# A second PSUM bank for the attention values, and the scan's decay moved to SBUF

## The chip, the cores and the metric

The kernel runs on one core of a Trainium2 chip. The metric is the device time of one execution in microseconds (us), as the median of several runs. Three runs of the kernel before took 405.23, 405.54 and 407.77 us.

## What is computed

One transformer layer with two recurrent gates. `x` is 4 batches of 256 tokens of 256 channels.

```python
x = x + attention(bi_wkv(x, f, f, w1, u1, cond))        # 16 heads of width 16, softmax, output projection
x = x + moe(bi_wkv(x, f, f, w2, u2, cond))              # 64 experts, top 6 in 4 of 8 groups, plus a shared one

def bi_wkv(r, k, v, w, u, time_emb):
    tf = sigmoid(sum(time_emb))                          # one number for each batch
    decay = exp(-exp(w)) * (0.5 + 0.5 * tf)              # one number for each channel and batch
    ek, ekv = exp(min(k, 30)), exp(min(k, 30)) * v
    nf, df = forward scans:  a = a * decay + ekv,  b = b * decay + ek
    nb, db = the same scans, backward
    num, den = nf + nb - ekv + exp(u + k) * v, df + db - ek + exp(u + k)
    return sigmoid(r) * (num / max(den, 1e-8)) * (0.8 + 0.2 * tf)
```

## The kernel before, in words

Channels lie on the 128 partitions in two chunks (KC = 2), tokens along the free dimension. Every engine has its own instruction list, written out by hand; an engine executes its list in order, and semaphores alone order the engines among each other.

**Recurrent gate.** For each batch `b`, VectorE clips (`clips`, L698 to L705), ACT takes exponentials (`exponentials`, L485), POOL makes `ekv` (L403), two differences (L405) and two products (L408) in `products(b)`: five operations of 128x512, all read from SBUF. VectorE runs 16 scans per batch (`scans`, L722 to L740), each 128x256: eight forward and eight backward; `ek` ones and `ekv` ones, for the decays of both gates and both chunks. A scan has two tensor inputs: `decay`, one number for each partition repeated along the row by a step of zero, and `ek` or `ekv`. `decay` is written once (L718), before the first scan. POOL adds a term to the forward scans in four `sums` (L422); VectorE adds forward and backward (`num_den`, L752), ACT and POOL turn the division into logarithms (L491, L426, L495), and VectorE multiplies to `hid1` (L774), or `hid2` (L852) for the second gate. For batch 0 VectorE does the sums itself (L763).

The order on VectorE is: all of batch 0; then clips and scans of batch 1, with `split_qk(0, 0)` between the eighth and ninth scan and `split_qk(0, 1)` between the twelfth and thirteenth (L782: the low parts of q and k, from a PSUM bank); then, within the main loop over `b`, the scans of batch `b + 2` between the `maximum` calls (L806) of batch `b`: four, two, two, then backward six, `hidden2(b - 1)`, and two. POOL's order is `products`, `sums(0, 2)`, `add_logs2` (L430), `sums(2, 4)`, `split_hidden` (L434), `add_logs1` (L426) for each `b`.

**Attention.** q and k are projected by TensorE (L1128), split into high and low parts, stored to DRAM and loaded back as stacked rows in `q_st` and `k_st` (SP's queue, L312 and L325). TensorE makes scores (L1139), VectorE takes their maxima (L806), TensorE makes the shifted scores (L1158), and ACT the probabilities (`probabilities`, L521). `values(b, grp)` (L1162) multiplies the probabilities of four heads by their values: 16 matmuls with 128x32 weights into partitions 0 to 127 of one bank, and ACT copies that bank to `o_raw` (`evacuate_o`, L528). There are 16 such calls. ACT's list has `evacuate_o` calls between `log_den` (L491), `reciprocal1` (L495), `round_hidden` (L554), `gate_exp` and the probabilities.

**PSUM.** Eight banks of 512 numbers for each partition: 0 and 1 scores, 2 and 3 shifted scores, 4 the values' output (`bank_o`, L213), 5 `decay` (L94, 16 numbers), 6 and 7 the other jobs in turn. The expert loop uses 0 and 1 for the hidden layer, and 2 to 5 for its sums.

**Expert loop.** 68 units; in each TensorE does 12 matmuls of 128x512, ACT three conversions, VectorE three operations (L1057, L1052, L959) and POOL one square (L457). It has neither scans nor `values`.

Of the kernel before, what the change touches and what calls it, by code (L numbers as in the profile page):

```python
# [17 lines left out]
P = 128  # L18
B, S, C = 4, 256, 256
TOK = B * S  # L20
KC = C // P
# [27 lines left out]
ACT = mybir.ActivationFunctionType  # L49
# [7 lines left out]
def bass_adaln_attn_ffn(nc, xT, fT, cond, vecs, w_in, w_out, gate_w, bv, gate_bias, tiles, out):  # L57
# [5 lines left out]
    with ExitStack() as ctx:  # L63
        def sb(name, shape, dt=F32):
            return ctx.enter_context(nc.sbuf_tensor(name, shape, dt))

        def sem(name):
            return ctx.enter_context(nc.semaphore(name))

        ps = ctx.enter_context(nc.psum_tensor("ps", [P, 8, 512], F32))  # L70
# [20 lines left out]
        cfac = sb("cfac", [P, B])  # L91
        dexp = sb("dexp", [P, 2 * KC])
        dbase = sb("dbase", [P, 2 * KC])
        decay = ps[:, 5, 0:2 * KC * B].rearrange("p (n b) -> p n b", b=B)  # L94

        clip = sb("clip", [P, 4, KC, S])
        gkv = clip[:, 0:2]
# [12 lines left out]
        v_aug = sb("v_aug", [P, 2, QT, H, 32])  # L110
# [7 lines left out]
        o_raw = sb("o_raw", [P, 4, S])  # L118
# [69 lines left out]
        t_ready, prob_ready, pv_ready, o_raw_ready = sem("t_ready"), sem("prob_ready"), sem("pv_ready"), sem("o_raw_ready")  # L188
# [21 lines left out]
        def bank_t(n):  # L210
            return ps[:, 2 + n % 2, :].rearrange("p (t q) -> p t q", t=QT)

        def bank_o():  # L213
            return ps[:, 4, 0:S]


        jobs = [("q", 0), ("k", 0), ("v", 0)]
        for b in range(B):
            nxt, last = b + 1 < B, b > 0
# [247 lines left out]
        def _(sc):  # L467
            a = nc.scalar
# [54 lines left out]
            def evacuate_o(b, grp):  # L523
                sc.wait_ge(pv_ready, 4 * b + grp + 1)
                if b > 0:
                    n = job_no[("ot", b - 1, 1)]
                    sc.wait_ge(misc_full[n % 2], n // 2 + 1)
                a.activation(o_raw[:, grp], bank_o(), ACT.Copy).then_inc(o_raw_ready, 1)  # L528

            def evacuate_o_ch(b):  # L530
                job_wait(sc, ("oc", b))
# [70 lines left out]
            for b in range(B):  # L602
# [3 lines left out]
                if b > 0:  # L606
                    probabilities(b - 1, H - 1, H)
                    evacuate_o(b - 1, 2)
                    evacuate_o(b - 1, 3)
# [19 lines left out]
                if b + 2 < B:  # L629
                    log_den(b + 2)  # L630
                evacuate_o(b, 0)
                if b > 0:
                    round_hidden(b - 1)
# [36 lines left out]
            with sc.Fori(0, (UNITS - 2 - HEAD) // RING) as i:  # L670
                for k in range(RING):
                    n = RING * i + HEAD + k
# [441 lines left out]
        def _(pe):  # L1114
            mm = nc.tensor.matmul
# [45 lines left out]

            def values(b, grp):  # L1162

                if 4 * b + grp > 0:
                    pe.wait_ge(o_raw_ready, 4 * b + grp)
                pe.wait_ge(v_ready, QT * (b + 1))
                pe.wait_ge(prob_ready, H * b + 4 * grp + 4)
                for kt in range(QT):
                    for j in range(4):
                        h = 4 * grp + j  # L1170
                        last = mm(bank_o()[32 * j:32 * j + 32, :], v_aug[:, b % 2, kt, h, :],  # L1171
                                  prob[:, (H * b + h) % PRING, kt, :], start=(kt == 0), stop=(kt == QT - 1))
                last.then_inc(pv_ready, 1)

# [55 lines left out]
            def second_half(b):  # L1230

                for h in range(HB):
                    if b > 0:
                        shifted_scores(b - 1, HB + h)
                    if h + 2 < HB:
                        scores(b, h + 2)
                    if h == HB - 2:
                        turn_max(b, 0)
                        scores(b, HB)
                        scores(b, HB + 1)  # L1240
                if b > 0:
                    values(b - 1, 2)
                scores(b, HB + 2)
                scores(b, HB + 3)
                if b > 0:
                    values(b - 1, 3)
# [27 lines left out]
            for b in range(B):  # L1274
# [24 lines left out]
                shifted_scores(b, 6)  # L1299
                shifted_scores(b, 7)  # L1300
                values(b, 0)
                if b + 1 < B:
                    scores(b + 1, 0)
# [31 lines left out]
            with pe.Fori(0, (NT - HEAD) // RING) as i:  # L1335
                for k in range(RING):
                    n = RING * i + HEAD + k
# [10 lines left out]
            with pe.Fori(0, (NT - 2 - RING) // RING) as i:  # L1348
                for k in range(RING):
                    n = RING * i + NT + 2 + RING + k  # L1350
# [49 lines left out]
```

## Time and profile before

| | us |
|---|---|
| median of three runs | 405.54 |
| the profiled execution's own time | 407.77 |
| its span, first to last instruction | 405.9 |
| VectorE (DVE) busy | 322.0 |
| TensorE (PE) busy | 317.9 |
| ACT busy | 201.4 |
| POOL busy | 126.4 |

The profile records one execution. PE is TensorE, PEld its weight loads, DVE VectorE, ACT ScalarE, POOL GpSimd, SPq the queue that issues DMAs. Idle time in front of an instruction is given in brackets with the instruction that ended it. The recurrent gates and the attention take the span up to about 196 us, the expert loop the rest.

### The profile page before, as it was taken

The page shows a single profiled execution, that of the slowest core. Times are in us where ns is not written, and L with a number is a line of the kernel's source. Part 1 is how long each engine was busy: PE and PEld are TensorE (multiplying, and loading weights), DVE is VectorE, ACT ScalarE, POOL GpSimd, SP SyncE. Part 2 cuts the span into 40 slices and gives each one's busy share as a digit, 9 for nine tenths or more (in the row PEclk, how much of TensorE's full clock was granted, in tenths as well). Part 3 has the DMA queues.
Part 4 walks back from the last instruction along what each step waited for, and adds up shares of the span by engine and source line. Part 5 has one row for each costly group of instructions (what it writes and reads, how often), then busy time and mean ns, then how long its engine had stood idle before and what let it go on. Part 6 is the DMA issues. An engine that isn't in the chain of part 4 may idle for free.

```text
span 405.9 us, 6016 instructions
## 1 busy us (share of the span) xinstructions
PE 317.9 (78%) x1552; PEld 245.0 (60%) x1552; DVE 322.0 (79%) x625; ACT 201.4 (50%) x373; POOL 126.4 (31%) x116
## 2 busy tenths in 40 slices
PE   0042378378858887877897897999999999999994
PEld 0031256165737565555665675888888888888882
DVE  6989888966897475686567995888888988888883
ACT  4131406162625264366555564666666666666651
POOL 1519424162050001001222342334334334334331
PEclk9999559658965896896999998999999999999999
DMA  5965907801760176300543544556655566666531
GB/s 174 169 166 151 155 6 185 129 0 56 155 107 3 52 159 103 106 10 8 170 137 131 154 167 156 140 201 186 189 190 192 183 196 190 192 185 190 194 140 52
DMA packets 33055, 55.09 MB, mean 136 GB/s; under 512 B 5207, under 2 KB 13831, under 8 KB 32011
## 3 DMA queue, kind: packets, MB, share of 16 engines
q1 hardware_dynamic: 33034, 54.85, 50.4%
q8 instruction: 9, 0.15, 0.2%
q14 instruction: 12, 0.09, 0.1%
HBM read 47.55 MB, written 5.52 MB: 131 GB/s over the span
## 4 chain that ended last, share of the span: by engine, by line
PE 48%; DVE 13%; issue 3%; ACT 3%; DMA 2%; POOL 1%; DVEq 0%; SPq 0%; ACTq 0%
PE ps L1256 7%; PE ps L1258 7%; PE ps L1257 6%; PE ps L1267 6%; PE ps L1268 6%; PE ps L1269 6%; PE ps L1171 3%; DVE q_st L959 2%; DVE scan L1052 2%; DVE mx L806 2%; PE ps L1139 2%; DMA k_st<-qk_split 2%; DVE qk_lo L1057 1%; PE ps L1158 1%; PE ps L1128 1%
## 5 line engine op out<-in xcount | busy, mean ns | idle before, releaser
L457 POOL TENSOR_TENSOR scan<-scan 128x512 f32<-128x512 f32 x68 | 73.3, 1078 | 137.8 <-ACT scan L584 136.1
L1057 DVE TENSOR_TENSOR qk_lo<-scan,qk_hi 128x512 fp32r<-128x512 f32 x68 | 69.3, 1019 | 31.7 <-ACT qk_hi L591 31.7
L584 ACT ACTIVATE scan<-ps 128x512 f32<-128x512 f32 x68 | 40.7, 599 | 50.2 <-PE ps L1258 50.0
L1267 PE MATMUL ps<-qk_hi,k_st 128*128 128x512 f32 x136 | 54.5, 401 | 4.5 <-DVE qk_lo L1057 4.3
L1256 PE MATMUL ps<-hid_hi,k_st 128*128 128x512 f32 x136 | 54.6, 401 | 2.0 <-DVE q_st L959 2.0
L577 ACT ACTIVATE k_st<-clip 128x512 fp32r<-128x512 f32 x68 | 42.8, 631 | 24.8 <-PE ps L1269 24.8
L1139 PE MATMUL ps<-k_st,q_st 96*128 96x256 f32 x128 | 34.8, 395 | 25.9 <-DMA k_st<-qk_split 22.6
L1258 PE MATMUL ps<-hid_hi,q_st 128*128 128x512 f32 x136 | 54.1, 398 | 0.0
L1257 PE MATMUL ps<-hid_lo,k_st 128*128 128x512 f32 x136 | 53.9, 396 | 0.0
L1268 PE MATMUL ps<-qk_lo,k_st 128*128 128x512 f32 x136 | 53.5, 393 | 0.0
L1269 PE MATMUL ps<-qk_hi,q_st 128*128 128x512 f32 x136 | 53.5, 393 | 0.0
L806 DVE TENSOR_REDUCE mx<-ps 128x2 f32<-128x512 f32 x64 | 42.3, 682 | 13.9 <-PE ps L1139 12.6
L959 DVE TENSOR_TENSOR q_st<-clip,k_st 128x512 fp32r<-128x512 f32 x68 | 48.6, 716 | 2.2 <-ACT k_st L577 2.2
L521 ACT ACTIVATE prob<-ps 128x512 f32<-128x512 f32 x64 | 36.5, 593 | 22.8 <-PE ps L1158 22.1
L1139 PEld LDWEIGHTS ps<-k_st,q_st 96*128 96x128 f32 x128 | 26.2, 268 | 33.6 <-DMA k_st<-qk_split 13.1
L1052 DVE TENSOR_TENSOR scan<-scan,ex 128x512 f32<-128x512 f32 x68 | 46.1, 678 | 0.2 <-DVE o_tok L826 0.2
L591 ACT ACTIVATE qk_hi<-scan 128x512 fp32r<-128x512 f32 x68 | 42.5, 624 | 2.8 <-DVE scan L1052 2.6
L1158 PE MATMUL ps<-q_st,k_st 98*128 98x256 f32 x128 | 33.3, 357 | 7.7 <-ACT prob L521 7.5
L1128 PE MATMUL ps<-hid,wi 128*128 128x256 f32 x64 | 18.2, 437 | 25.9 <-DVE hid L774 25.9
L1267 PEld LDWEIGHTS ps<-qk_hi,k_st 128*128 128x128 f32 x136 | 25.6, 188 | 14.5 <-DVE qk_lo L1057 8.2
L1158 PEld LDWEIGHTS ps<-q_st,k_st 98*128 98x128 f32 x128 | 24.2, 230 | 14.0 <-ACT prob L521 9.5
L1128 PEld LDWEIGHTS ps<-hid,wi 128*128 128x128 f32 x64 | 13.8, 225 | 29.3 <-issue 27.1
(118 smaller groups left out, 461.8 us busy)
## 6 DMA issues: line engine op xcount, KB each, us to landing
clip<-in_tiles SPq DMA_DIRECT2D x68, 256.0 KB, 3.0
ex<-gates SPq DMA_DIRECT2D x136, 128.0 KB, 2.9
q_st<-qk_split SPq DMA_DIRECT2D x16, 256.0 KB, 4.8
k_st<-qk_split SPq DMA_DIRECT2D x32, 128.0 KB, 5.6
qk_split<-qk_hi SPq DMA_DIRECT2D x8, 256.0 KB, 2.2
qk_split<-qk_lo SPq DMA_DIRECT2D x8, 256.0 KB, 2.2
f_sb<-in_fT SPq DMA_DIRECT2D x4, 256.0 KB, 10.5
x_sb<-in_xT SPq DMA_DIRECT2D x4, 256.0 KB, 9.7
```

What stands on the lines that cost most here:

```text
L457: g.tensor_tensor(sq[:, k], relu[:, k], relu[:, k], ALU.mult).then_inc(sq_ready, 1)
L959: TT(t_lo[:, k], raw[:, k], t_hi[:, k].bitcast(F32), ALU.subtract).then_inc(t_lo_ready, 1)
L1052: TT(act[:, k], sq[:, k], spread[:, s], ALU.mult).then_inc(act_ready, 1)
L1057: TT(act_lo[:, k], act[:, k], act_hi[:, k].bitcast(F32), ALU.subtract).then_inc(act_lo_ready, 1)
L1139: last = mm(bank_s(n)[:, qt], q_st[0:MAXROW, slot(b, h // HB), h % HB, qt * P:(qt + 1) * P], k_st[0:MAXROW, slot(b, h // HB), h % HB, :], ...
L1158: last = mm(bank_t(n)[:, kt], k_st[0:MAXROW + 2, slot(b, h // HB), h % HB, kt * P:(kt + 1) * P], q_st[0:MAXROW + 2, slot(b, h // HB), h % ...
L1256: mm(bank_h(k), w_hi, x_hi, start=(c == 0), stop=False)
L1257: mm(bank_h(k), w_hi, x_lo, start=False, stop=False)
L1258: last = mm(bank_h(k), w_lo, x_hi, start=False, stop=(c == KC - 1))
L1267: mm(acc, w_hi, act_hi[:, k], start=first, stop=False, skip_group_check=True)
L1268: mm(acc, w_hi, act_lo[:, k], start=False, stop=False, skip_group_check=True)
L1269: last = mm(acc, w_lo, act_hi[:, k], start=False, stop=final, skip_group_check=True)
```

## The change

`decay` becomes an SBUF tensor of the same shape. Bank 5, free by that, becomes a second bank for the values: calls of `values` alternate between banks 4 and 5, and a call waits for the copy of the call before the last in place of the last.

```diff
-        decay = ps[:, 5, 0:2 * KC * B].rearrange("p (n b) -> p n b", b=B)
+        decay = sb("decay", [P, 2 * KC, B])
...
-        def bank_o():
-            return ps[:, 4, 0:S]
+        def bank_o(n):
+            return ps[:, 4 + n % 2, 0:S]
...
-                a.activation(o_raw[:, grp], bank_o(), ACT.Copy).then_inc(o_raw_ready, 1)
+                a.activation(o_raw[:, grp], bank_o(4 * b + grp), ACT.Copy).then_inc(o_raw_ready, 1)
...
-                if 4 * b + grp > 0:
-                    pe.wait_ge(o_raw_ready, 4 * b + grp)
+                if 4 * b + grp > 1:
+                    pe.wait_ge(o_raw_ready, 4 * b + grp - 1)
...
-                        last = mm(bank_o()[32 * j:32 * j + 32, :], v_aug[:, b % 2, kt, h, :],
+                        last = mm(bank_o(4 * b + grp)[32 * j:32 * j + 32, :], v_aug[:, b % 2, kt, h, :],
```

## Rows read from the trace of the kernel before

**Rows 1.** The page: span, and TensorE's granted clock in 40 slices of 10.15 us.
```profile
span 405.9 us, 6016 instructions
...
PEclk9999559658965896896999998999999999999999
```

**Rows 2.** The waits of TensorE: us in total, times, longest.
```profile
PE ps L1128 <- DVE hid L774: 25.9, 1, 25.9
PE ps L1139 <- DMA k_st<-qk_split: 22.6, 4, 11.0
...
PE ps L1171 <- ACT o_raw L528: 2.6, 3, 1.6
```

**Rows 3.** Groups of one line: count, then shortest/median/longest ns.
```profile
L738 DVE TENSOR_TENSOR_SCAN scan<-ps,ex x32: 660/662/691, 8.7 to 112.7; 128x256 f32<-128x256 f32 x32
...
L1057 DVE TENSOR_TENSOR qk_lo<-scan,qk_hi x68: 671/1112/1232, 200.9 to 399.4; 128x512 fp32r<-128x512 f32 x68
...
L1052 DVE TENSOR_TENSOR scan<-scan,ex x68: 675/678/692, 198.9 to 398.0; 128x512 f32<-128x512 f32 x68
...
L1063 DVE TENSOR_TENSOR f_sb<-ps,x_sb 128x512 f32<-128x512 f32 x4 | 2.6, 680 | 1.7 <-PE ps L1269 1.7
```

**Rows 4.** Windows (us, busy and count of PE PEld DVE ACT POOL); stage B's timeline.
```profile
8.70:16.00 7.30, 0.00 (x0) 0.00 (x0) 7.26 (x13) 2.12 (x4) 6.17 (x5) 1.00 1.12 181
28.30:37.30 9.00, 5.18 (x20) 3.82 (x18) 8.75 (x16) 3.64 (x8) 7.95 (x7) 1.00 0.26 87
...
36.35 0.85 DVE L782 SCALAR_TENSOR_TENSOR qk_lo<-ps,vec,qk_hi 128x256 fp32r<-128x256 f32 x2
...
47.02 1.20 PE L1139 MATMUL ps<-k_st,q_st 96*128 96x256 f32 x4 [10.99 <-DMA k_st<-qk_split]
```

**Rows 5.** Timeline: VectorE with two SBUF operands, beside POOL and alone.
```profile
25.04 0.75 DVE L774 SCALAR_TENSOR_TENSOR hid<-num,cfac,den 128x512 f32<-128x512 f32 x1 [0.70 <-ACT den L495]
...
77.14 2.36 DVE L752 TENSOR_TENSOR num<-scan 128x512 f32<-128x512 f32 x2
...
77.62 1.33 POOL L426 TENSOR_TENSOR den<-den,ex 128x512 f32<-128x512 f32 x1 [6.82 <-ACT den L491]
...
86.74 2.96 POOL L408 TENSOR_TENSOR clip<-ex,f_sb 128x512 f32<-128x512 f32 x2
87.36 1.22 DVE L774 SCALAR_TENSOR_TENSOR hid<-num,cfac,den 128x512 f32<-128x512 f32 x1
...
118.60 1.28 DVE L752 TENSOR_TENSOR num<-scan 128x512 f32<-128x512 f32 x2
```

**Rows 6.** Timeline of stage C (main loop, b = 0).
```profile
60.61 2.50 POOL L422 TENSOR_TENSOR scan<-scan,ex 128x512 f32<-128x512 f32 x2 [7.21 <-DVE scan L738]
...
62.29 0.88 DVE L782 SCALAR_TENSOR_TENSOR qk_lo<-ps,vec,qk_hi 128x256 fp32r<-128x256 f32 x2 [0.66 <-ACT qk_hi L505]
...
81.87 0.80 PE L1139 MATMUL ps<-k_st,q_st 96*128 96x256 f32 x2 [1.34 <-DVE mx L806]
```

**Rows 7.** Timeline of stage D (main loop, b = 1).
```profile
98.60 0.87 DVE L782 SCALAR_TENSOR_TENSOR qk_lo<-ps,vec,qk_hi 128x256 fp32r<-128x256 f32 x2 [0.68 <-ACT qk_hi L505]
...
110.92 2.43 DVE L738 TENSOR_TENSOR_SCAN scan<-ps,ex 128x256 f32<-128x256 f32 x4
...
112.59 2.50 POOL L422 TENSOR_TENSOR scan<-scan,clip 128x512 f32<-128x512 f32 x2
...
114.43 1.21 DVE L852 SCALAR_TENSOR_TENSOR hid<-num,cfac,den 128x512 f32<-128x512 f32 x1
```

**Rows 8.** Timeline: `values` calls that wait, and what comes behind the first of them.
```profile
119.33 1.94 PE L1171 MATMUL ps<-prob,v_aug 128*32 128x256 f32 x16 [1.60 <-ACT o_raw L528]
...
122.41 0.63 ACT L495 ACTIVATE den<-den 128x512 f32<-128x512 f32 x1 [2.44 <-POOL den L426]
...
123.85 0.80 PE L1158 MATMUL ps<-q_st,k_st 98*128 98x256 f32 x2 [0.57 <-ACT prob L521]
...
193.99 1.07 PE L1171 MATMUL ps<-prob,v_aug 128*32 128x256 f32 x16 [0.50 <-ACT o_raw L528]
```

## The prediction

> **What bounds the kernel now.** I read the page first, then the waits, the groups of instructions, and the timeline around the two things the diff touches.
>
> The page gives the profiled execution a span of 405.9 us [rows 1]. VectorE is busy for four fifths of it, but that is an average over two parts. From about 196 us on the expert loop runs, without a scan and without a `values` call, so the diff can act only before that. There the waits [rows 2] are long and few: TensorE waits 25.9 us for the first `hid1` (VectorE, line 774), and 22.6 us in four pieces for a `k_st` load. Against these, all TensorE waits for ACT's `o_raw`, which a second bank could take away, come to 2.6 us in three pieces. That is the most the visible purpose of the edit can be worth, 0.6% of the time.
>
> So the edit that comes along with it decides: `decay` leaves PSUM bank 5 for SBUF. It is an operand of all 64 scans. The timeline of the first two stages [rows 4] shows VectorE without a hole there: 7.26 us busy of 7.30, and 8.75 of 9.00. POOL works beside it for 6.17 us (5 operations) and 7.95 us (7 operations). VectorE is what sets when `hid1(0)`, `split_qk` and through it the `k_st` load happen; each microsecond that a scan loses there is a microsecond of the kernel.
>
> **What two SBUF operands cost beside POOL.** A scan now reads one operand from PSUM and one from SBUF. Its 32 executions of one kind take 660 to 691 ns [rows 3], although many run beside POOL (7 POOL operations inside the second stretch of [rows 4]): POOL does not hold it up. VectorE operations with both operands in SBUF are another matter [rows 5]. Two `num` additions take 1.28 us when POOL is quiet (118.60), and 2.36 us when POOL's `den` addition starts at 77.62, inside the first of them: 1.08 us more, nearly a whole POOL operation (1.33 us). At 87.36 `hid1` arrives inside the first of two POOL products and takes 1.22 us, where the one at 25.04 takes 0.75; the two products take 2.96 us, where such a pair takes 2.50 [rows 6]. Each waits for the other's instruction to end, and the waiting one goes next. In the expert loop it is the same: line 1057, issued while POOL squares, takes 1112 ns, and line 1052, of the same size but issued when POOL has ended, 678 ns [rows 3].
>
> After the change a scan has both operands in SBUF. No row shows a scan of that kind, so its price is bounded from both sides: nothing, if a scan does not compete (then also no gain: 128x512 with one PSUM operand takes 680 ns on line 1063, with two SBUF operands 678 on line 1052 [rows 3], 0.002 us each, 0.1 us over 64 scans); or 1.08 us for each POOL operation that falls among scans, up to that operation's full 1.27 us. I take 1.08, the row it is nearest to: a two-operand stream with POOL arriving in the middle.
>
> The Trainium skill ("SBUF — State Buffer", section "Who interferes with whom") says that a VectorE instruction with two SBUF inputs contends with a GpSimd instruction that reads SBUF, one with at most one SBUF input does not, and that the holder keeps the shared port for the whole instruction. The rows above show this for additions and products; no row shows it for a scan. By that rule the change costs the sum below; without it, it costs nothing.
>
> The Trainium skill ("VectorE: DVE Perf Modes", section "The TRN2 errata — SBUF-src ops pay a fixed extra latency per instruction") prices a PSUM source at 120 cycles and an SBUF source at 58, at 0.96 GHz: an estimate of 65 ns less for each scan, 4.1 us over 64. The pair 680 and 678 ns speaks against it here.
>
> **The sum, stage by stage.** A scan starts every 0.59 us (4 in 2.43 us [rows 7], the last lasting 0.66).
>
> *Stage A, batch 0, 8.7 to 16 us.* Twelve scans stand in a row and five POOL operations (`products(0)`) beside them [rows 4]. POOL asks during the second scan and then always has the next one ready, as VectorE has. They take turns: five scans each wait for one POOL operation, 5 x 1.08 = 5.4 us. The first addition behind them met POOL's last 0.1 us and no longer does. Net +5.3 us on `hid1(0)`, for which TensorE is waiting [rows 2].
>
> *Stage B, batch 1, 28.3 to 40.4 us.* Twelve scans come ahead of `split_qk(0,"k")` at 36.35, whose low part must be stored before the `k_st` load that lets TensorE start at 47.02 [rows 4]. POOL has nine operations (five `products`, four `sums`; seven of them are in the window of the row). Six go between the scans before the first `split_qk`; the seventh runs under that `split_qk`, which has a PSUM operand and does not compete, and delays the next scan by 0.1; two more go between the next scans. Net 8 x 1.08 + 0.1 = +8.8 us. What hid POOL until now was that a scan with `decay` in PSUM needs nothing of POOL's. Behind `split_qk` come four scans that now meet no POOL operation, so that part does not change, and both VectorE's next work (`maximum`) and the load arrive 8.8 us later.
>
> *Stage C, main loop b = 0, scans of batch 2.* The first POOL sum [rows 6] asks during the third scan, and the fourth waits 1.08 us; VectorE idled 0.66 us behind these scans for ACT's `qk_hi` [rows 6], so 0.4 is left. The third sum reaches into the seventh scan (+0.25) and the fourth into the first backward scan (+0.1). All this goes to TensorE, which at 81.87 waits 1.34 us for VectorE's `mx` [rows 6]: about +0.8 us.
>
> *Stage D, b = 1, scans of batch 3.* Again one sum among the first four scans, less 0.68 us idle: +0.4 [rows 7]. The six backward scans from 110.92 meet three POOL operations (the log sum, two sums; the last two are the 2.50 us at 112.59): +3.24. The `hid2` behind them took 1.21 us since it waited for the last of the sums; the sums are now past, -0.5. Net +3.1 us.
>
> *Stages b = 2 and 3 and the expert loop* have no scan: 0.
>
> *The second bank.* Three waits [rows 8]. The first, near 78 us, is the 0.5 that the other two leave of the 2.6 in [rows 2]; TensorE then waits for `mx` until 81.87 in any case [rows 6]: 0. At 119.33 it is 1.60 us, the largest. What TensorE waits for behind it is a probability, at 123.85: ACT does these in order behind `reciprocal1` at 122.41, which waited for POOL's `den`. ACT's order is not changed, so starting `values` 1.6 us earlier only makes the wait at 123.85 longer: 0. At 193.99, ahead of the expert loop, 0.50 us is on the path: -0.5 us. If all three came out in full it would be -2.6.
>
> Sum: 5.3 + 8.8 + 0.8 + 3.1 - 0.5 = +17.5 us. The profiled execution took 407.77 us, with 405.9 of span and 1.9 around it, so it would become 425.3. It is the highest of the three runs; the same step from their median, 405.54, gives 423.0 us, 4.3% slower.
>
> **Rivals.**
>
> 1. *A scan does not take the port that POOL needs* and only the bank counts. For it: no row has such a scan, and a scan uses each operand at half the pace of an addition. Against it: everything with two SBUF operands in [rows 3, 5] waits. Then 405.54 - 0.5 = 405.0 us, or 402.9 with all 2.6. This is the side on which it isn't slower. It decides in stage A already: scans beside `products(0)` would still take 0.66 us.
>
> 2. *Each turn costs the whole POOL operation, 1.27 us*, because nothing of its start overlaps the other's end: 6.2 + 10.3 + 1.0 + 3.9 - 0.5 = +20.9, 426.4 us. TensorE's clock can add to this: the page has two slices at the lower level (1.2 GHz) behind its long idle time from 36 to 47 us [rows 1], and longer idle times could prolong such stretches. Sixteen `values` matmuls take 1.94 us at that level and 1.07 at the upper one [rows 8]; three such groups' worth on the path is 2.6 us, hence 429.
>
> 3. *The later stages absorb their share*, since DMA (part of the 22.6 us in [rows 2] falls there) or ACT, not VectorE, ends last there: only A and B count, 14.1 - 0.5, 419.1 us, or 417.0 with the full 2.6 for the bank.
>
> **How the numbers follow.** A forecast of turns at 1.08: chance 0.62. Rival 2: 0.16. Rival 3: 0.12. Rival 1: 0.10. The range from 417 to 429 holds the first three with their bounds and leaves rival 1 out. The measurement tells a change from none at about 1%, 4 us: slower takes the first three, 0.90; same has nearly all of rival 1, 0.09; faster 0.01.
>
> **What would show each step.** Right: the scans' group, now `scan<-decay,...`, with a mean near 0.9 to 1.0 us (18.9 us of waits over 64: 0.67 + 0.30) and a maximum near 1.75, while its minimum stays near 0.66; POOL operations in stages A and B longer or apart by a scan; the first `hid1` at 30.3 instead of 25.04; the first scores at about 61 instead of 47.0; the expert loop unchanged and starting about 17.5 us later; no wait of `values` for the preceding `o_raw`. Wrong: a maximum of the scans below 0.75 us (rival 1), a first `hid1` that is not later, or shifts of A and B that are there at 61 us and gone at 196.

## The result, and the profile after

The changed kernel took 420.51 us (median of 4 runs, 419.2 to 427.56) where the kernel before, beside it, took 406.37. The ratio is 1.0336, with a 95% interval from 1.0283 to 1.039: some 13.7 us slower. The forecast was 423.0, in a range from 417 to 429. All ratios of this document leave out executions in a slower state of the chip, here the one of 427.56 us, so a ratio need not be that of the medians, which lie 14.1 us apart here. The profiled execution took 422.82 us, with a span of 421.0.

The page of the changed kernel, to be read against [rows 1] and the small table ahead: VectorE is busy for 18.1 us more and POOL for 6.7 us more, though neither has an instruction more. A digit of `PEclk` is TensorE's granted clock in tenths of full speed (2.4 GHz); 5 is its lower level, 1.2 GHz.

```profile
span 421.0 us, 6016 instructions
...
PE 320.3 (76%) x1552; PEld 246.8 (59%) x1552; DVE 340.1 (81%) x625; ACT 201.3 (48%) x373; POOL 133.1 (32%) x116
...
PEclk9999655976895589889599999999999999999999
```

The scans' line (count, then shortest, median and longest in ns), and the same two groups with busy us and mean ns, against [rows 3] and, in the last two lines, the groups of the kernel before (`scan<-ps`):

```profile
L738 DVE TENSOR_TENSOR_SCAN scan<-decay,ex x32: 658/697/1710, 8.8 to 129.0; 128x256 f32<-128x256 f32 x32
L738 DVE TENSOR_TENSOR_SCAN scan<-decay,ekv x32: 658/666/1682, 18.6 to 133.0; 128x256 f32<-128x256 f32 x32
...
L738 DVE TENSOR_TENSOR_SCAN scan<-decay,ex 128x256 f32<-128x256 f32 x32 | 33.8, 1118 | 2.0 <-ACT ex L485 1.6
L738 DVE TENSOR_TENSOR_SCAN scan<-decay,ekv 128x256 f32<-128x256 f32 x32 | 23.9, 800 | 0.4 <-DVE qk_lo L782 0.2
...
L738 DVE TENSOR_TENSOR_SCAN scan<-ps,ex 128x256 f32<-128x256 f32 x32 | 19.3, 668 | 2.0 <-ACT ex L485 1.6
L738 DVE TENSOR_TENSOR_SCAN scan<-ps,ekv 128x256 f32<-128x256 f32 x32 | 19.6, 667 | 0.4 <-DVE qk_lo L782 0.2
```

The shortest scan of the first kind takes 658 ns, where it took 660 before, so an SBUF `decay` costs nothing by itself. The longest is 1710: 0.66 us for the scan, and the 1.27 us of one POOL operation less a little overlap. The two groups are busy for 57.7 us, where they were 38.9 before; that is all of VectorE's growth. (Busy time counts an overlap of two scans once, so it is less than count times mean.)

Stages A and B in the timeline (start us, duration, engine, line, instruction, count), against [rows 4] and [rows 5]. The first line is the kernel before, the others are the changed kernel:

```profile
8.74 4.75 DVE L738 TENSOR_TENSOR_SCAN scan<-ps,ex 128x256 f32<-128x256 f32 x8 [0.77 <-ACT ex L485]
...
8.76 9.89 DVE L738 TENSOR_TENSOR_SCAN scan<-decay,ex 128x256 f32<-128x256 f32 x8 [0.77 <-ACT ex L485]
...
11.07 3.25 POOL L405 TENSOR_TENSOR ex<-ex 128x512 f32<-128x512 f32 x2
14.29 3.24 POOL L408 TENSOR_TENSOR clip<-ex,f_sb 128x512 f32<-128x512 f32 x2
...
30.08 0.75 DVE L774 SCALAR_TENSOR_TENSOR hid<-num,cfac,den 128x512 f32<-128x512 f32 x1 [0.70 <-ACT den L495]
...
33.35 4.50 DVE L738 TENSOR_TENSOR_SCAN scan<-decay,ex 128x256 f32<-128x256 f32 x4 [0.79 <-ACT ex L485]
37.76 6.49 DVE L738 TENSOR_TENSOR_SCAN scan<-decay,ekv 128x256 f32<-128x256 f32 x4
44.17 0.84 DVE L782 SCALAR_TENSOR_TENSOR qk_lo<-ps,vec,qk_hi 128x256 fp32r<-128x256 f32 x2
45.16 4.50 DVE L738 TENSOR_TENSOR_SCAN scan<-decay,ex 128x256 f32<-128x256 f32 x4
49.58 0.84 DVE L782 SCALAR_TENSOR_TENSOR qk_lo<-ps,vec,qk_hi 128x256 fp32r<-128x256 f32 x2
...
60.16 1.19 PE L1139 MATMUL ps<-k_st,q_st 96*128 96x256 f32 x4 [11.56 <-DMA k_st<-qk_split]
```

The first `hid1` starts 5.0 us later (30.08 against 25.04 in [rows 5]), the second `split_qk` 13.2 (49.58 against 36.35), the first scores 13.1 (60.16 against 47.02). POOL's pairs take 3.25 us in place of 2.5: it waits for scans as scans wait for it. A scan that waits for one POOL operation is called a turn. Four scans took 2.43 us before ([rows 4] hold only the counts, [rows 7] such a row); here the fours read 4.50, 6.49 and 4.50, with two, four and two turns in them. The eight turns cost 8.2 us, 1.02 each.

Stages C and D, against [rows 6] and [rows 7]. The last line is the kernel before, the one ahead of it the same `mx` in the changed kernel:

```profile
72.43 3.46 DVE L738 TENSOR_TENSOR_SCAN scan<-decay,ex 128x256 f32<-128x256 f32 x4
76.19 0.88 DVE L782 SCALAR_TENSOR_TENSOR qk_lo<-ps,vec,qk_hi 128x256 fp32r<-128x256 f32 x2 [0.30 <-ACT qk_hi L505]
...
125.21 5.50 DVE L738 TENSOR_TENSOR_SCAN scan<-decay,ex 128x256 f32<-128x256 f32 x4
...
131.80 0.72 DVE L852 SCALAR_TENSOR_TENSOR hid<-num,cfac,den 128x512 f32<-128x512 f32 x1
...
136.68 0.68 DVE L806 TENSOR_REDUCE mx<-ps 128x2 f32<-128x512 f32 x1
...
119.80 0.68 DVE L806 TENSOR_REDUCE mx<-ps 128x2 f32<-128x512 f32 x1
```

In C one turn (3.46 against 2.43) is partly taken up by idle time, as 0.30 us of wait is left of 0.66. In D three turns make 5.50 of 2.43, and the `hid2` behind them, free of POOL now, takes 0.72 in place of 1.21.

### The profile page after: what moved, and what is told of

It is laid out like the page before. It is cut to its first block, busy times and chain, and to the rows that moved or that the text cites. A ratio compares the mean times of both kernels' runs of the same rounds, so it can differ in the third digit from the quotient of the medians.

```text
span 421.0 us, 6016 instructions
## 1 busy us (share of the span) xinstructions
PE 320.3 (76%) x1552; PEld 246.8 (59%) x1552; DVE 340.1 (81%) x625; ACT 201.3 (48%) x373; POOL 133.1 (32%) x116
## 4 chain that ended last, share of the span: by engine, by line
PE 46%; DVE 12%; issue 3%; ACT 3%; DMA 2%; POOL 1%; DVEq 0%; SPq 0%; ACTq 0%
PE ps L1256 6%; PE ps L1258 6%; PE ps L1267 6%; PE ps L1257 6%; PE ps L1268 6%; PE ps L1269 6%; PE ps L1171 3%; DVE q_st L959 2%; DVE scan L1052 2%; DVE mx L806 2%; PE ps L1139 1%; DMA k_st<-qk_split 1%; PE ps L1158 1%; DVE qk_lo L1057 1%; PE ps L1128 1%
## 5 line engine op out<-in xcount | busy, mean ns | idle before, releaser
L1128 PE MATMUL ps<-hid,wi 128*128 128x256 f32 x64 | 19.9, 470 | 31.0 <-DVE hid L774 31.0
L738 DVE TENSOR_TENSOR_SCAN scan<-decay,ex 128x256 f32<-128x256 f32 x32 | 33.8, 1118 | 2.0 <-ACT ex L485 1.6
L1128 PEld LDWEIGHTS ps<-hid,wi 128*128 128x128 f32 x64 | 14.9, 244 | 34.3 <-issue 31.8
```

## The experiments

All times are medians; each ratio is to the kernel before in the same set of runs.

### The parts alone: e1 and e2

e1 is the kernel before with `decay` alone changed:

```diff
-        decay = ps[:, 5, 0:2 * KC * B].rearrange("p (n b) -> p n b", b=B)
+        decay = sb("decay", [P, 2 * KC, B])
```

> decay in SBUF, one bank for the values as before. Theory (scans and POOL take turns; the second bank is worth almost nothing): scans up to about 1.7 us where POOL works, the first hid1 at 30.1 us, split_qk(0,1) at 49.6, time about 14 to 15 us above the kernel before, within 1.5 us of the changed kernel. Rival (the second bank costs or gains several us): this run differs from the changed kernel by more than 2 us.

Measured: 423.85 us, ratio 1.0414 (1.0351 to 1.0476). The longest scan is 1711 ns, the first `hid1` at 30.09, the second `split_qk` at 49.59. The slowdown is that of `decay`. Against the changed kernel it came out 3.3 us higher, where the theory allowed 1.5 and the rival, a second bank that is worth several us, asked for more than 2: on this mark the rival had it, though the two ran in different sets and the intervals of their ratios overlap. e7 and e8 below ask about that.

e2 is the second bank without the cost. The scans have all been done before the ninth `values` call, so bank 5 can hold `decay` first and values later. The edit is to the changed kernel:

```diff
-        decay = sb("decay", [P, 2 * KC, B])
+        decay = ps[:, 5, 0:2 * KC * B].rearrange("p (n b) -> p n b", b=B)
...
         def bank_o(n):
-            return ps[:, 4 + n % 2, 0:S]
+            return ps[:, 4 + (n % 2 if n >= 8 else 0), 0:S]
...
-                if 4 * b + grp > 1:
-                    pe.wait_ge(o_raw_ready, 4 * b + grp - 1)
+                n = 4 * b + grp
+                if n > 0:
+                    pe.wait_ge(o_raw_ready, n if n <= 8 else n - 1)
```

> decay stays in PSUM bank 5 until the last scan has been done; from the ninth values call on (b = 2) calls alternate between banks 4 and 5. Theory: scans stay at 0.66 us, the wait of 0.5 us ahead of the expert loop is gone, time 0.5 us under the kernel before at most, not distinguishable (within 1%). Rival (the slowdown has to do with the second bank): it shows up here, 3 us or more above the kernel before.

Measured: 404.42 us, ratio 0.9952 (0.9887 to 1.0017), scans at 657 to 691 ns. The bank does not slow the kernel.

### Is it POOL's reading? e3 and e4

Both replace six of POOL's lines by fills of the same tiles with a constant, e3 in the changed kernel, e4 in the kernel before. Both leave out the gates' real values. One of the six:

```diff
-                g.tensor_tensor(ekv[:], ex[:, 0], f, ALU.mult).then_inc(pool_pre, 1)
+                g.memset(ekv[:], 1.0).then_inc(pool_pre, 1)
```

> The changed kernel, but POOL's ekv, differences, products, sums and log sums are fills of the same tiles with a constant: POOL writes the same 128x512 tiles and reads nothing; waits and signals unchanged. Left out: the gates' real values. Theory (the scan's second SBUF input competes with POOL's reading): all scans at 0.66 us, the first hid1 at about 25 us, the time within 1% of the same fills in the kernel before (e4). Rival (a scan with decay in SBUF is slow whatever POOL does, or POOL's writes count too): scans above 0.75 us somewhere and 5 us or more above e4.

> The kernel before with the same fills in place of POOL's work (left out: the gates' real values); control for e3. Theory: as POOL's work isn't on the path of the kernel before, except in the ACT and POOL chain behind the log sums, 401 to 406 us. Rival (POOL's reads already cost the kernel before much): below 400 us.

Measured: 401.08 us (ratio 0.9875, 0.9814 to 0.9936) and 402.02 us (0.9889, 0.9845 to 0.9933). The scans of e3, with `decay` in SBUF:

```profile
L738 DVE TENSOR_TENSOR_SCAN scan<-decay,ex x32: 662/667/693, 8.8 to 110.9; 128x256 f32<-128x256 f32 x32
L738 DVE TENSOR_TENSOR_SCAN scan<-decay,ekv x32: 662/668/692, 13.4 to 113.9; 128x256 f32<-128x256 f32 x32
```

and its stage A:

```profile
8.77 4.77 DVE L738 TENSOR_TENSOR_SCAN scan<-decay,ex 128x256 f32<-128x256 f32 x8 [0.77 <-ACT ex L485]
9.82 0.52 POOL L403 MEMSET ekv<- 128x512 f32 x1 [7.46 <-ACT ex L485]
10.29 0.98 POOL L405 MEMSET ex<- 128x512 f32 x2
```

POOL writes the same tiles in the midst of the scans, and not one scan is longer than 693 ns. (`split_hidden` still reads, but first at 117.59 us, behind the last scan.) Where `decay` moves, the second bank comes with it and POOL reads nothing beside the scans, the two kernels lie 0.9 us apart, with intervals that overlap; where POOL reads, 13.7 us. So two things are needed for the cost, an SBUF `decay` and a reading POOL. A fill is also shorter (0.52 us against 1.27), so what e4 gains on the kernel before doesn't measure POOL's reading alone. Yet it isn't because the fills are short that the scans of e3 don't wait: a scan that waited for a fill of 0.52 us, less the 0.24 by which a turn is cheaper than POOL's operation of 1.27, would take an estimated 0.94 us.

### Where on the path: e5

In the changed kernel, `decay` stays in bank 5 for batches 0 and 1 and is copied to SBUF for batches 2 and 3, with the second bank from the start:

```diff
-        decay = sb("decay", [P, 2 * KC, B])
+        decay = ps[:, 5, 0:2 * KC * B].rearrange("p (n b) -> p n b", b=B)
+        decay_sb = sb("decay_sb", [P, 2 * KC, B])
...
+            def keep_decay():
+                dve.wait_ge(decay_ready, 2 * KC)
+                v.tensor_scalar(decay_sb[:], decay, 1.0, None, ALU.mult).then_inc(decay_ready, 1)
...
+                table = decay if b < 2 else decay_sb
```

> The changed kernel, but decay is in PSUM bank 5 for the scans of batches 0 and 1 and is copied to SBUF (one more VectorE operation, 0.2 us) for those of batches 2 and 3; the second bank for all values calls. Theory: stages A and B (5.0 and 8.2 us of delay in the changed kernel) vanish, C and D stay: split_qk(0,1) at 36.4 us as before, hid2(0) 3 to 4.5 us later than before, time 408 to 410 us. Rival (the later stages are absorbed by DMA, ACT or the clock): within 1 us of the kernel before. Rival (only part of A and B is on the path): above 412 us.

Measured: 407.65 us, ratio 1.0057 (1.002 to 1.0094), 2.3 us above the kernel before, 0.4 under what was expected. A and B are gone, and D is there:

```profile
L744 DVE TENSOR_TENSOR_SCAN scan<-ps,ex x16: 662/664/692, 8.7 to 35.7; 128x256 f32<-128x256 f32 x16
...
L744 DVE TENSOR_TENSOR_SCAN scan<-decay_sb,ex x16: 657/680/1708, 57.9 to 115.5; 128x256 f32<-128x256 f32 x16
...
36.30 0.85 DVE L788 SCALAR_TENSOR_TENSOR qk_lo<-ps,vec,qk_hi 128x256 fp32r<-128x256 f32 x2
...
111.63 5.51 DVE L744 TENSOR_TENSOR_SCAN scan<-decay_sb,ex 128x256 f32<-128x256 f32 x4
117.07 1.24 DVE L744 TENSOR_TENSOR_SCAN scan<-decay_sb,ekv 128x256 f32<-128x256 f32 x2
118.23 0.72 DVE L858 SCALAR_TENSOR_TENSOR hid<-num,cfac,den 128x512 f32<-128x512 f32 x1
```

The same scan on the same engine takes up to 692 ns while its `decay` is in PSUM, and up to 1708 later. `hid2` starts 3.8 us later than before (118.23 against 114.43 in [rows 7]), as expected. By the two ratios the first two stages are 11.4 us of the change (13.7 - 2.3), an estimate across two sets of runs, where the timeline has them 13.2 us later; the later two are not absorbed: they show, less what the bank gives back.

### How long does the waiting side wait? e6

In the changed kernel, POOL's two differences become one operation of twice the size, and so do its two products:

```diff
-                for n in range(2):
-                    g.tensor_tensor(gk[:, n], gk[:, n], ex[:, 0], ALU.subtract).then_inc(pool_pre, 1)
+                g.tensor_tensor(gk[:], gk[:], ex[:, 0].unsqueeze(1).broadcast_to([P, 2, KC, S]),
+                                ALU.subtract).then_inc(pool_pre, 2)
...
```

> The changed kernel, but POOL's two differences are one operation of 128x1024, and so are its two products. Theory (the waiting side waits until the other's instruction ends, whatever its size): the longest scan takes 2.7 to 3.0 us in place of 1.7, fewer scans are long, and the total over a stage is the same, time within 2 us of the changed kernel. Rival (the port is shared out in small pieces, or goes by time): the longest scan stays near 1.7 us and more scans are slowed.

Measured: 422.67 us, ratio 1.0472 (1.0403 to 1.0541); its own kernel before took 405.55, so it is 2.2 us above the changed kernel of the first set, a little more than the 2 us that were expected at most. The medians of its own set lie 17.1 us apart, where those of the first set lie 14.1 apart. Its scans, and its stage A:

```profile
L737 DVE TENSOR_TENSOR_SCAN scan<-decay,ex x32: 657/683/2764, 8.8 to 130.3; 128x256 f32<-128x256 f32 x32
...
8.77 10.00 DVE L737 TENSOR_TENSOR_SCAN scan<-decay,ex 128x256 f32<-128x256 f32 x8 [0.77 <-ACT ex L484]
9.86 1.27 POOL L403 TENSOR_TENSOR ekv<-ex,f_sb 128x512 f32<-128x512 f32 x1 [7.48 <-ACT ex L484]
11.08 2.72 POOL L404 TENSOR_TENSOR ex<-ex 128x1024 f32<-128x1024 f32 x1
13.94 2.54 POOL L407 TENSOR_TENSOR clip<-ex,f_sb 128x1024 f32<-128x1024 f32 x1
```

The longest scan went from 1710 to 2764 ns, and the median from 697 to 683: fewer scans wait, each for the whole of a longer operation. Eight scans take 10.00 us in place of 9.89. So a scan waits for the whole of POOL's instruction, and not for a share of a bandwidth, and in stage A the delay is about the same however POOL's reads are cut. Over all stages it isn't quite: the `mx` behind stage D starts at 138.00, 1.3 us later than in the changed kernel (136.68). How much of the rest of e6's time comes from the merging is not shown.

### What is the bank worth? e7 to e11

e7 is the changed kernel again, e8 is e1 again, e9 and e11 are e2 again, and e10 is the kernel before itself in the place of a changed one.

> The changed kernel itself, on the same chip as e8 and e9. e1 came out 3 us above the changed kernel, from another set of runs, where 0.5 us was expected. Theory (spread of TensorE's clock from run to run): with more rounds side by side e7 and e8 lie within 2 us of each other, both 13 to 18 us above the kernel before. Rival (the second bank is worth some 3 us once scans are slow, as more waits for o_raw open up): e7 at least 2.5 us under e8, with intervals apart.

> decay in SBUF, one bank (as e1). Theory: 14 to 18 us above the kernel before, within 2 us of e7. Rival: at least 2.5 us above e7.

> As e2: decay in PSUM, second bank from b = 2 on. Theory (the bank is worth 0.5 us): 0 to 1 us under the kernel before, ratio 0.997 to 1.000. Rival (worth 2 us or more): ratio 0.995 or less, with the interval below 1.

> The kernel before, unchanged, in the place of a changed one; control for e11 and e9. If ratios of 0.994 come from TensorE's clock alone, this run too can lie half a per cent off 1 and have executions with a mean clock of 0.914 or more, near 401 us. If the late bank is what does it, this run is at 1.000 within 0.3% and has no such execution.

> The late bank of e2 and e9 a third time. If the bank is worth 0.7 us (what the gap between the last two copies of o_raw gives in e7 against e8): ratio 0.998, within 2 us of e10. If it is worth 2 us or more: ratio 0.995 or less again and at least 1.5 us under e10.

| | us | ratio | 95% interval |
|---|---|---|---|
| e7, changed | 419.84 | 1.0346 | 1.031 to 1.0383 |
| e8, decay only | 421.98 | 1.038 | 1.0337 to 1.0423 |
| e9, late bank | 404.04 | 0.9942 | 0.9909 to 0.9976 |
| e10, kernel before | 404.87 | 1.0014 | 0.9969 to 1.0059 |
| e11, late bank | 403.98 | 0.9922 | 0.987 to 0.9975 |

e7 and e8 differ by 2.1 us, with intervals that overlap: neither the theory (within 2 us) nor the rival (2.5 and intervals apart) got what it asked for. The late bank was under the kernel before three times, in medians over all executions by 1.5 us (e2), 1.8 (e9) and 1.1 (e11), and by 2.3 us in e9 if one goes by the ratio. Twice the interval lies below 1, which is what the rival asked for in e9. In e11 it is worth less than it seems, as its ratio rests on seven of twelve executions, and the median of e11 is 0.9 us under e10, where the rival asked for 1.5. e10 answers its own question both ways: its ratio is 1.000 within 0.3%, as it should be if the bank makes the difference, yet it has executions near 401 us, as it should if the clock does. Its executions run from 401.07 us at a mean granted clock of 0.918 (of full speed) to 406.75 at 0.892.

What can be pinned down is at the head of the expert loop. e7 and e8 are both at the upper level of the clock there. TensorE in e7:

```profile
205.51 1.93 PE L1171 MATMUL ps<-prob,v_aug 128*32 128x256 f32 x32
207.38 0.51 PE L1256 MATMUL ps<-hid_hi,k_st 128*128 128x512 f32 x1
```

and in e8:

```profile
207.18 1.07 PE L1171 MATMUL ps<-prob,v_aug 128*32 128x256 f32 x16
208.75 1.07 PE L1171 MATMUL ps<-prob,v_aug 128*32 128x256 f32 x16 [0.50 <-ACT o_raw L528]
209.75 0.51 PE L1256 MATMUL ps<-hid_hi,k_st 128*128 128x512 f32 x1
```

From the first of these `values` calls to the expert loop it is 1.87 us with two banks and 2.57 with one: 0.70 us. The level of the clock moves this stretch by more than the bank does. The profiled execution of the changed kernel had its calls there at the lower level, as e4's with one bank; the changed kernel first, then e4:

```profile
207.72 3.64 PE L1171 MATMUL ps<-prob,v_aug 128*32 128x256 f32 x32
211.29 0.79 PE L1256 MATMUL ps<-hid_hi,k_st 128*128 128x512 f32 x1
...
186.66 1.94 PE L1171 MATMUL ps<-prob,v_aug 128*32 128x256 f32 x16
189.10 1.94 PE L1171 MATMUL ps<-prob,v_aug 128*32 128x256 f32 x16 [0.50 <-ACT o_raw L528]
190.96 0.50 PE L1256 MATMUL ps<-hid_hi,k_st 128*128 128x512 f32 x1
```

That is 3.57 us with two banks and 4.30 with one, 0.73 us. In the other two places the bank takes the wait away and nothing moves. The waits of `values` for `o_raw` in e8 are

```profile
PE ps L1171 <- ACT o_raw L528: 4.5, 3, 2.4
```

and none is left in e7. Yet at the largest wait of [rows 8] (119.33) the two copies of `o_raw` around it start 4.03 us apart in the kernel before, 4.02 in the changed kernel, and 4.03 in e7 and in e8, and at the first wait (near 78 us before) 2.99 in e7 and 3.00 in e8. So 0.7 us of the bank is shown.

The other 1 to 2 us by which kernels with it were faster in medians are not shown to be the bank's. Differences of that size arise where it cannot act. e9's profiled execution was already 4.2 us ahead of the profile before when it came to bank 5 (the ninth copy of `o_raw`, the last from bank 4 alone, at 149.54 against 153.70), and up to there the two programs run the same instructions. e7 was 1.4 us ahead of e8 at the first copy of `o_raw` (90.30 against 91.71), ahead of which no `values` call waits in either. And the expert loop, which has no `values` call, takes 197.5 us from its first to its last `relu` in e7 and 199.1 in e8. The profile before has 199.1 and e10, the same kernel, 197.6; of the late banks e9 has 197.6 and e11 199.1. In the profile before and in e11 the granted clock is 0.83 from 245 to 255 us, in e10 and e9 it is 1.00. So 1.5 us come and go with the clock, with either number of banks. In e9 the mean clock was 0.914 or more in four of twelve executions and in none of the 17 beside it, but e7's median clock (0.8925) was no higher than e8's (0.895). Whether the denser matmuls of the bank change how often the clock is high is open.

## Why the prediction was right

- **Two SBUF operands make scan and POOL take turns.** This carried the forecast and had no row for a scan; e3 and e4 show it by taking POOL's reading away, e5 by taking `decay` back for two of the four batches, and e6 shows that a turn lasts a whole instruction. Rival 1 is out. The rule of the Trainium skill ("SBUF — State Buffer", "Who interferes with whom") holds for the scan in each of its parts: it contends against reads (1.7 us), not against fills (0.69), and not with one operand in PSUM (0.69), and it waits for the whole instruction (2.76 us in e6).
- **The price of a turn**, forecast at 1.08 us, measured 1.03 in stage A (five turns, 9.89 us against 4.75 for eight scans) and 1.02 in stage B. Rival 2's 1.27 is out: 0.2 us of a waiting operation's start lies under the end of the one it waits for.
- **The stages.** A: 5.3 forecast, 5.0 measured. B: 8.8, 8.2. C: 0.8, 1.0 (`hid1` of batch 2 at 101.60 against 87.36 is 14.2 later, after 13.2 at the end of B). D: 3.1, 2.6 (the first `mx` behind it starts 16.9 us later, at 136.68 against 119.80). Together 18.0 forecast and 16.9 measured. The time alone, 420.5, lies nearer to rival 3 (419.1) than to the forecast; what puts rival 3 out is that with A and B gone e5 is still 2.3 us above the kernel before, and that the `mx` behind D is 16.9 us late.
- **An SBUF operand by itself** was put at no gain, by the rows of 680 and 678 ns. The median scan takes 667 ns in e3 and 666 in e4, which has `decay` in PSUM beside the same fills. The estimate of 65 ns less for each scan, worked out from the Trainium skill ("VectorE: DVE Perf Modes", "The TRN2 errata — SBUF-src ops pay a fixed extra latency per instruction"), does not show.
- **The second bank** was forecast at -0.5 us, and -0.7 is shown. The comparisons in time give -2.1 (e7 against e8) and -2.3 (e9), of which the rest is not shown to be the bank's. That the wait of 1.60 us would be worth nothing was right: the copies around it kept their distance.
- **The sum** came out too high. 16.9 - 0.7 is 16.2, and the two measurements of the change give 13.7 and 14.0, so 3.5 to 3.8 of the 17.5 us did not come. About 1.1 of that is the 18 turns, which were cheaper, and 0.2 the bank; the other 2.2 to 2.5 us have no shown cause. Part may be the clock: the profiled execution ended 15.1 us later than that of before, having been 16.6 later at the head of the expert loop (first `relu` at 213.28 against 196.69). Between 246 and 254 us the kernel before had a granted clock of 0.79, which amounts to an estimated 3.4 us at the lower level, and the changed one had no such stretch in the expert loop, which is 1.5 us shorter there (197.6 against 199.1).
- **The check list.** The maximum (1710 forecast near 1750), the minimum, the first `hid1` (30.08 for 30.3), the first scores (60.16 for 61) and the vanished waits came as said. The mean over all scans is 0.96 us, (1118 + 800) / 2 ns, where 0.97 stood in the working. That this agrees so well is in part luck: the working has 18.9 us of waits, but 18 turns at 1.08 and the two partial waits of 0.1 and 0.35 us add up to 19.9, and it is the cheaper turns that bring the measured waits, (0.959 - 0.6675) x 64, down to 18.7.

## What to carry to other kernels

Ask of every operand that moves between PSUM and SBUF how many SBUF inputs the VectorE instruction has afterwards, and what POOL reads in the same stretch; a table of 64 bytes per partition, moved out of PSUM by itself, cost 15 to 17 us here (e8 and e1), though no scan became slower where POOL wasn't reading. If a bank is wanted, share it over time: `decay` until the last scan, values afterwards (e9: ratio 0.9942, 0.9909 to 0.9976) showed no cost in three comparisons, and 0.7 us of gain is shown for a second bank at the head of the expert loop. And a wait of TensorE is worth only what does not reappear at the next semaphore, so compare the distance of the two events around it, not the wait.

## What the runs showed that was not expected

- The cost hardly depends on how POOL's reads are cut: the same reads in fewer, longer instructions moved the longest scan from 1.71 to 2.76 us and eight scans of stage A by only 0.11 us.
- The unchanged kernel has executions 5.7 us apart on one chip (401.07 at a mean clock of 0.918, 406.75 at 0.892), more than the second bank is worth in any measurement here. Three comparisons of the late bank (e2, e9, e11) were not enough to separate a local gain of 0.7 us from what the clock adds.
- The expert loop, the same instructions in all these kernels, takes 197.6 or 199.1 us in the profiles of one and the same kernel (e10 and before), by one stretch at the lower clock.
